# The fills of the odd attention slots in another order, and four buffers for the exponentials

## The diff under test

In the slots that have a projection tile and a k or q half (7, 9, 11, 13, 15, 17, 19 and 21 of each batch, 64 in all), the k or q half moves between the two sets of transposes and the tile moves behind the second. Slots 0, 1, 3 and 5, which have no tile, keep 4 of the 12 matmuls between and 8 behind. ScalarE and VectorE read the k or q half out in the following slot, as before. VectorE adds a tile that stands behind after it has copied the second set. The exponentials have four places in turn instead of two, and each waits for the transposes of the unit four before instead of two before. In slots 17 and 19 the group-norm matmul still stands last in `BEHIND`.

```diff
--- before.py
+++ after.py
@@ -114,10 +114,10 @@
     for p in range(1, PAIRS):
         for n, (kind, h) in enumerate((("k", 0), ("k", 1), ("q", 0), ("q", 1))):
             d = max(PAIR_SLOTS * (p - 1) + 2 * n - 1, 0)
-            first = 0 if between[d] else KT
-            if first:
-                between[d].append(Fill(kind, p, h, 0, 0, first, 1))
-            behind[d].append(Fill(kind, p, h, 0, first, 3 * KT, 1))
+            first = 3 * KT if between[d] else KT
+            behind[d], between[d] = between[d], [Fill(kind, p, h, 0, 0, first, 1)]
+            if first < 3 * KT:
+                behind[d].append(Fill(kind, p, h, 0, first, 3 * KT, 1))
     behind[U_MEAN // 2].append(Fill("g", 0, 0, 0, 0, 1, 0))
     behind[U_VAR // 2].append(Fill("g", 0, 0, 1, 0, 1, 0))
     return between, behind
@@ -150,8 +150,8 @@
 
 
 USES = [bank_uses(b) for b in range(B)]
-FIRST_TILE = next(f for at in BETWEEN for f in at if f.kind == "o")
 POSTS = 6
+PR = 4
 BANK_BATCH = [n + POSTS for n in USES[0][1]]
 
 
@@ -204,7 +204,7 @@
         pt = at("pt", [P, 2 * MT * HALF], 5 * KT * N, F32R)
         p_even = at("p_even", [P, MT, HALF], 5 * KT * N)
         nx_hi = at("nx_hi", [P, KT, N], 6 * KT * N, F32R)
-        pr = sb("pr", [P, 2, N])
+        pr = sb("pr", [P, PR, N])
         wqk = sb("wqk", [P, 2, KT, 2 * P], F32R)
         wp = sb("wp", [P, 2, 2, C], F32R)
         trow = sb("trow", [P, N])
@@ -726,7 +726,7 @@
                     pe.wait_ge(t_free[h], t + 1)
                     for j in range(4):
                         last = nc.tensor.transpose(tps[h][:, j * P:(j + 1) * P],
-                                                   pr[:, i % 2, (4 * h + j) * P:(4 * h + j + 1) * P], idn[:])
+                                                   pr[:, i % PR, (4 * h + j) * P:(4 * h + j + 1) * P], idn[:])
                     last.then_inc(t_ready[h], 1)
 
             def pv0(b, g, blocks):
@@ -959,7 +959,7 @@
                 act.wait_ge(maxed, m + 1)
                 if free is not None:
                     act.wait_ge(t_ready[1], free)
-                nc.scalar.activation(pr[:, i % 2, :], sps[unit[0]][:], ACT.Exp, bias=nmax[:, i % 4:i % 4 + 1],
+                nc.scalar.activation(pr[:, i % PR, :], sps[unit[0]][:], ACT.Exp, bias=nmax[:, i % 4:i % 4 + 1],
                                      accum_out=rsum[:, i // GRP % 2, col:col + 1]).then_inc(s_free[unit[0]], 1)
 
             def p_out(t, u):
@@ -1049,15 +1049,15 @@
                 last_batch = b == B - 1
                 m, tn = b * M_BATCH, b * T_BATCH
                 for d in range(SLOTS):
-                    for f in BEHIND[d - 1] if d > 0 else ():
-                        if f.kind in "kq":
+                    for f in BETWEEN[d - 1] + BEHIND[d - 1] if d > 0 else ():
+                        if f.kind in "kq" and ends(f):
                             fill_hi(b, f)
                     if d > 0 and pv_of(d - 1) is not None and pv_of(d - 1)[1][-1] == MT - 1:
                         move(b, pv_of(d - 1)[0])
                     p_out(tn + 2 * d, 2 * d)
                     for u in (2 * d + 2, 2 * d + 3):
                         if u < UNITS:
-                            exp(u, m + u, att(b, u), tn + u - 1, place(u))
+                            exp(u, m + u, att(b, u), tn + u - PR + 1 if u >= PR else None, place(u))
                     for k in (2 * d - U_VALUE - 1, 2 * d - U_VALUE):
                         if 0 <= k < KT and not last_batch:
                             next_hi(b, k)
@@ -1095,7 +1095,7 @@
                         act.wait_ge(o_ready[k], n + 1)
                     p_hi(tn + i, i)
                     if i + 2 < MT:
-                        exp(i + 2, m + i + 2, s_unit(b, first + i + 2), tn + i + 1, (i + 2) % GRP)
+                        exp(i + 2, m + i + 2, s_unit(b, first + i + 2), tn + i + 3 - PR if i + 2 >= PR else None, (i + 2) % GRP)
                 if not last_batch:
                     act.wait_ge(x_in, b * 32 + 32)
                     group_norm(xb, GN_NEXT)
@@ -1252,6 +1252,8 @@
                 k, n = fill_bank(b, f)
                 cols = slice(f.h * HALF, (f.h + 1) * HALF)
                 if f.kind == "o":
+                    if (f.p, f.h, f.c) == (0, 0, 0):
+                        dve.wait_ge(y_in, b * 16 + 16)
                     dve.wait_ge(o_ready[k], n + 1)
                     tile = y[:, f.c, cols]
                     if f.p == 0:
@@ -1323,17 +1325,19 @@
                     if d % 2 == 1:
                         g = d // 2
                         inverse(att(b, 2 * d + 1), 2 * d + 1, b * (16 * R_BATCH) + 16 * (g - 1) if g >= 2 else None)
-                    for f in behind(b, d - 1) if d > 0 else ():
-                        fill_out(b, f)
+                    for f in BETWEEN[d - 1] + behind(b, d - 1) if d > 0 else ():
+                        if f.kind != "o" and ends(f):
+                            fill_out(b, f)
                     for u in (2 * d + 2, 2 * d + 3):
                         if u < UNITS:
                             row_max(att(b, u), m + u, u)
                     for f in BETWEEN[d]:
                         if f.kind == "o":
-                            if f == FIRST_TILE:
-                                dve.wait_ge(y_in, b * 16 + 16)
                             fill_out(b, f)
                     p_out(b * T_BATCH + 2 * d + 1, 2 * d + 1)
+                    for f in BEHIND[d]:
+                        if f.kind == "o":
+                            fill_out(b, f)
                     if b < B - 1:
                         next_norm(b, 2 * d)
                         next_norm(b, 2 * d + 1)
```

## The program it belongs to

```python
# x: (8, 512, 32, 32) float32, so 8 batches of 512 channels x 1024 positions
# layer 0: 8 heads of 64 channels
qkv = einsum('bchw,oc->bohw', group_norm(x), w_qkv) + b_qkv
q, k, v = split(qkv)                          # each (8, 8 heads, 64, 1024)
attn = softmax(einsum('bhcn,bhcm->bhnm', q, k) * 64 ** -0.5)
out = einsum('bhnm,bhcm->bhcn', attn, v)
x = x + einsum('bchw,oc->bohw', out, w_proj) + b_proj
# layer 1: the same with one head of 512 channels, group norm and 1x1 projections
x = x + conv1x1(attention(group_norm(x)), proj_w, proj_b)
```

## Where the time went without the edit

| What | Value |
|---|---|
| median of three runs | 3283.53 us |
| profiled execution, its own time | 3284.87 us |
| its span | 3282.6 us |
| TensorE matmul busy | 3240.5 us (99%) |
| VectorE busy | 1888.6 us (58%) |
| ScalarE busy | 1344.4 us (41%) |
| mean granted TensorE clock | 0.997 |
| TensorE's share of the chain that ended last | 93%, issue 3% |
| slot 15 of one batch, VectorE: one statistics instruction, then four aggregates | 0.68 us, then 0.20 and 0.30 us |
| slot 16, ScalarE and VectorE: high and low part of the k or q half | 0.69 and 0.75 us |
| slot 16, TensorE: start of its projection tile after the start of the slot before | 1003.31 - 993.95 = 9.36 us |
| gap between weight loads from the k or q half to the scores | 0.35 us |

### Profiler output for the unedited kernel

The page is one execution under the profiler, slowest core; times in us unless marked ns, Lnnn a source line. Parts: engine busy times, 40 slices in busy tenths (PEclk is TensorE's granted clock), DMA queues, the critical chain, the costliest instruction groups (busy, mean ns, idle before and its releaser), DMA issues.

```text
span 3282.6 us, 49098 instructions
## 1 busy us (share of the span) xinstructions
PE 3240.5 (99%) x20050; PEld 2520.5 (77%) x20050; DVE 1888.6 (58%) x2745; ACT 1344.4 (41%) x2279; POOL 586.8 (18%) x651
## 2 busy tenths in 40 slices
PE   8999999999999999999999999999999999999989
PEld 5777887778877788777887778777787778877768
DVE  4666456673566635666356653667536764466643
ACT  3554225542355423553245532456224552245521
POOL 0223002230032300232003310124101240012300
PEclk9999999999999999999999999999999999999999
DMA  8322122220222302223022120221212212121111
GB/s 297 95 63 101 39 77 72 72 99 28 97 52 68 123 10 94 68 59 113 13 90 72 59 110 17 91 68 61 107 38 82 65 53 106 46 78 40 27 52 33
DMA packets 90069, 240.62 MB, mean 73 GB/s; under 512 B 29044, under 2 KB 39540, under 8 KB 79736
## 3 DMA queue, kind: packets, MB, share of 16 engines
q1 hardware_dynamic: 89848, 237.48, 22.4%
HBM read 205.68 MB, written 29.66 MB: 72 GB/s over the span
## 4 chain that ended last, share of the span: by engine, by line
PE 93%; issue 3%; DVE 2%; ACT 1%; DMA 1%; SPq 0%; POOL 0%; POOLq 0%; DVEq 0%
PE ops L637 22%; PE tps L728 16%; PE sps L683 14%; PE ops L742 14%; PE sps L716 12%; PE sps L637 8%; PE tps L637 3%; PE sps L651 2%; PE sps L781 1%; DVE pt L1240 1%; DMA wv_place<-wv_split 1%; ACT p_even L970 0%; ACT pr L962 0%; DMA w_raw<-in_wq 0%; DVE osum L1448 0%
## 5 line engine op out<-in xcount | busy, mean ns | idle before, releaser
L1224 DVE TENSOR_REDUCE nmax<-sps 128x1 f32<-128x1024 f32 x512 | 603.1, 1220 | 385.3 <-PE sps L716 375.8
L962 ACT ACTIVATE pr<-sps,nmax 128x1024 f32<-128x1024 f32 x576 | 639.0, 1118 | 337.8 <-DVE nmax L1434 298.5
L728 PEld LDWEIGHTS tps<-idn,pr 128*128 128x128 f32 x4608 | 515.2, 141 | 153.6 <-issue 114.5
L728 PE MATMUL tps<-idn,pr 128*128 128x128 f32 x4608 | 613.1, 276 | 13.9 <-ACT p_even L970 8.2
L1506 POOL TENSOR_TENSOR ob<-osum,rb 64x256 fp32r<-64x256 f32 x240 | 205.1, 855 | 2309.8 <-ACT osum L986 2300.8
L716 PE MATMUL sps<-kq 64*128 64x512 f32 x3072 | 424.7, 408 | 1.2 <-ACT v L944 1.2
L716 PEld LDWEIGHTS sps<-kq 64*128 64x128 f32 x3072 | 270.0, 184 | 136.0 <-issue 91.5
L637 PE MATMUL sps<-kq,xn 128*128 128x512 f32 x1536 | 363.0, 393 | 0.0
L637 PEld LDWEIGHTS sps<-kq,xn 128*128 128x128 f32 x1536 | 284.8, 188 | 57.5
L637 PE MATMUL ops<-xn,wqk 128*128 128x512 f32 x1152 | 296.2, 401 | 0.0
L637 PE MATMUL ops<-pt,v 128*128 128x256 f32 (+1 forms) x1536 | 271.4, 337 | 0.0
(11 more groups left out here) (141 smaller groups left out, 3573.4 us busy)
## 6 DMA issues: line engine op xcount, KB each, us to landing
rb<-inverse_sums SPq DMA_DIRECT2D x144, 256.0 KB, 3.7
pt<-m_split SPq DMA_DIRECT2D x16, 2048.0 KB, 7.9
wqk<-wqk_split SPq DMA_DIRECT2D x31, 1024.0 KB, 5.0
y<-in_x SPq DMA_DIRECT2D x8, 2048.0 KB, 7.9
out_x<-y SPq DMA_DIRECT2D x64, 256.0 KB, 2.1
wp<-wp_split SPq DMA_DIRECT2D x30, 512.0 KB, 4.6
trow<-in_x SPq DMA_DIRECT2D x28, 512.0 KB, 4.0
xa<-in_x SPq DMA_DIRECT2D x7, 2048.0 KB, 7.8
```

Of the source, the lines that this page charges most:

```text
L728: last = nc.tensor.transpose(tps[h][:, j * P:(j + 1) * P], pr[:, i % 2, (4 * h + j) * P:(4 * h + j + 1) * P], idn[:])
L962: nc.scalar.activation(pr[:, i % 2, :], sps[unit[0]][:], ACT.Exp, bias=nmax[:, i % 4:i % 4 + 1], accum_out=rsum[:, i // GRP % 2, col:col + ...
L1224: op.tensor_reduce(out=nmax[:, i % 4:i % 4 + 1], in_=src[:], axis=AX.X, op=ALU.max, negate=True).then_inc(maxed, 1)
```

## On the chip

Change in run time: +0.52%.

The kernel takes 3301.17 us after the change (median of five runs, 3299.69 to 3302.48), against 3283.53 us before (3283.33 to 3284.49): 1.0052 times as long, 95% interval 1.0041 to 1.0063. That is 17.6 us, and the forecast was 3303 us.

A forecast was written before the change was run, and what follows sets the result against it. The prediction took TensorE, busy for 99% of the span, to bound the kernel. It summed 3283.5 + 17 (bank wait) + 3 (second wait) = 3303 us, range 3294 to 3309.

The forecast's parts named there:

- both terms: The bank wait in slots 17 and 19, 17 us, and the smaller wait on bank 1 in even slots, 3 us.
- Nothing to win: Odd slots: TensorE's own sum stays in another order; four exponential places free ScalarE from a wait the next scores don't share.
- The size of the bank wait: Slots 17 and 19, seven batches: group-norm matmul waits for VectorE to free bank 0, 1.2 us, fourteen times, 17 us.
- The second wait: Even slots' tile waits for bank 1 behind VectorE's k or q correction; slot 15 about 0.4 us late; some 3 us together.
- The way to the other side: Fills-to-scores turn shortens 0.35 us in 64 slots, 22 us, bank wait halved: about 3271 us; faster by over 0.2%: 0.05.

## Review

### Why the prediction was right on the cause, and a little high in both terms

**The cause.** The kernel became 17.6 us slower, and 15.7 us of it come from one place: in slots 17 and 19 of seven batches a 4-column group-norm matmul stands behind a projection tile in the same PSUM bank. TensorE runs its program in order and is busy for 99% of the span, so what it waits there is lost. It waits until VectorE has waited for the second set of transposes, copied it (1.29 us) and added the tile (0.68 us). Each of these fourteen slots became 1.12 us longer. With the old order put back in these two slots alone the kernel took 3286.87 us against 3285.02 before; with the new order in these two slots alone it took 3301.38. With the whole change kept and only the small matmul moved ahead, it took 3288.89.

**Nothing to win.** The forecast was that TensorE's sum stays the same in another order, and that four places for the exponentials free ScalarE from a wait that held nobody up. That holds: the four places alone, in the old order, gave a ratio of 0.9998 (0.9989 to 1.0007), and the reordered odd slots without a group-norm matmul last as long as before to within 0.03 us. The four places may still be what keeps these slots free of loss, which the forecast did not weigh for the new order. With two, the second exponential of slot 15 would have to wait for the late second set, which is through near 1005.12. An estimate from the rows of the trace after the change: at 1.13 us it would end near 1006.25, while the scores that need its tile start at 1006.00. No run has the new order with two places, so this is not shown.

**The size of the bank wait.** The forecast set the load of the small matmul 1.2 us later and took that as the loss of the slot, 17 us in all. The load of slot 17 came 1021.83 - 1013.97 = 7.86 us behind the start of its slot, against 1015.28 - 1008.66 = 6.62 before, so 1.24 us later. The loss of the slot is 1.12 us. The step left out is the turn to the scores: before, 0.44 us passed from this load to them, after it 0.32. That the load itself came out so close is in part luck. The forecast put the second set 1013.78 - 1008.66 = 5.12 us behind the start of the slot, and it came 5.28 behind it (1019.25 - 1013.97): it counted the tile and the transposes back from the weight load at 1015.28, while they are times between matmuls, and the small matmul's own row starts at 1015.51. It took the 0.70 us until ScalarE copies the first set for VectorE's copy of the second, which followed after 0.64. And it added 1.28 and 0.68 us for copies and tile, while the tile starts 1.21 us behind the start of the copies (1019.89 to 1021.10). The first error made the forecast too early, the other two too late, and they nearly cancel.

**The second wait.** The forecast gave 3 us to the tile of the even slots, which waits for the k or q correction to leave bank 1: 0.4 us in slot 16, and slots 9, 11 and 13 just in time. The place was right, and the size was twice too large: slot 16 lost 0.18 us, seven times, 1.3 us. The term that was mis-sized is VectorE's series. Durations of 0.68 + 0.68 + 0.5 + 0.75 = 2.61 us were added end to end, and the series took 2.37 (1006.17 to 1008.54). The correction itself took 0.70, and the records of neighbours overlap: the tile at 1006.17 and the statistics at 1006.77 start 0.60 apart though the tile is given 0.68, and the correction starts at 1007.84, 0.08 before the aggregates end. Behind slots 9, 11 and 13 the wait did not come: slots 10, 12 and 14, whose tiles it would hold up, did not grow, and slots 9, 11 and 13 themselves by about 0.02, 0.01 and 0.02. Both terms were a little too high, so 3303 us stands above the measured 3301.17.

**The way to the other side.** The forecast's case for a faster kernel was that the turn of about 0.35 us from the fills to the scores shrinks when a short tile stands last. It does not: in slot 15 the gap in the weight loads before the scores is 0.36 us after the change and 0.35 before.

Here is that turn, before and then after the change (the row of the weight loads, slot 15 to 16, each from its own timeline):

```profile
1000.87 1.23 PEld L716 LDWEIGHTS sps<-kq 64*128 64x128 f32 x12 [0.35 <-issue]
```

```profile
1006.00 1.23 PEld L716 LDWEIGHTS sps<-kq 64*128 64x128 f32 x12 [0.36 <-issue]
```

### What to carry to other kernels

When work moves on an engine that never rests, the sum of its matmuls says nothing of the cost; go through each slot and ask for every bank who wrote it last, who reads it out, and what stands before that read in the reader's own program. The exceptional slots, here 14 of 256 with one tiny extra matmul, decide the result. A row in the list of waits that occurs exactly as often as they do points at them; the kernels with only those slots put back, or only those slots changed, prove it (3286.87 and 3301.38 us). The Trainium skill says in "Perfetto Trace Analysis", section "Matmuls", that independent groups should rotate through different PSUM banks, so that the reading of one overlaps the next. The case agrees on the cost of sharing a bank: behind the tile of the same bank the small matmul made a slot of 8.18 us, and ahead of it, with the bank already read out, one of 7.17. The other bank would not have been free sooner here: VectorE reads the low part of the k half out of it from 1021.69 to 1022.43, behind the tile, while the load in bank 0 came at 1021.83. So the order in the reader's program counts as much as the number of the bank; no run put the small matmul into the other bank.

### What the runs showed of the hardware

The listed wait of TensorE (0.84 us) and the idle time of its weight loads (1.28 us) lay on either side of the true loss of the slot (1.12 us); the distance between the starts of two slots gave the number. A matmul of four columns costs more between a set of transposes and the k half (0.22 us) than between the k half and the scores (0.12 us): with it ahead of the k half, slot 17 was 0.93 / 7 = 0.13 us longer than before, where it stood behind.
